# Operations of the sort and the row sums placed between dependent node steps on VectorE

**Trace summary.** One profiled execution on the slowest core, in us unless ns is written; L12 is line 12 of the kernel. 1 busy time (PEld: TensorE's weight loads), 2 busy tenths in 40 slices (PEclk: granted clock), 3 DMA queues, 4 the chain that ended last, 5 costly groups with the idle time before them and its releaser, 6 DMA issues. The chain is left out here.

```text
span 4922.0 us, 87068 instructions
## 1 busy us (share of the span) xinstructions
PE 3747.3 (76%) x17113; PEld 2891.5 (59%) x17114; DVE 3496.2 (71%) x11262; ACT 1864.4 (38%) x5506; POOL 3509.6 (71%) x3618
## 2 busy tenths in 40 slices
PE   3989898998989898999987466666666666666665
PEld 2766666666667666666665355555555555555554
DVE  8888888888888888888886555556556565566554
ACT  2333333333333333333332244444444444444443
POOL 2777777777777777777773577777777777777775
PEclk8999999999999999999998688888888888888887
DMA  3666666666666656566666344444444444644443
GB/s 121 170 174 167 173 163 168 165 166 165 165 167 164 170 162 170 164 167 166 164 166 88 97 112 113 113 112 112 111 112 113 112 112 113 109 113 112 111 113 84
DMA packets 546632, 679.29 MB, mean 138 GB/s; under 512 B 341874, under 2 KB 379360, under 8 KB 546222
## 3 DMA queue, kind: packets, MB, share of 16 engines
q0 software_dynamic: 172416, 464.26, 35.6%
q1 hardware_dynamic: 359216, 201.09, 15.7%
q10 hardware_dynamic: 14976, 13.69, 0.8%
HBM read 648.41 MB, written 29.43 MB: 138 GB/s over the span
## 5 line engine op out<-in xcount | busy, mean ns | idle before, releaser
L752 POOL DMA_INDIRECT rows<-in_x,picked x1785 | 1759.9, 986 | 651.2 <-issue 458.9
L1660 POOL DMA_INDIRECT nbr<-nodetab,nbr_idx x1700 | 1613.4, 949 | 528.8 <-issue 505.4
L798 PE MATMUL bank<-rows,hot 128*128 128x320 f32 x3570 | 1228.7, 443 | 5.4 <-DVEq L1329 5.4
L783 PE MATMUL bank<-w_edge,feats 128*128 128x258 f32 x3264 | 1002.3, 397 | 222.8 <-ACT bank L925 207.0
L925 ACT COPY bank<-b_edge 128x258 f32<-128x258 f32 x1635 | 610.5, 378 | 1350.0 <-DVE unused L1153 1349.5
L1690 PE MATMUL bank<-nbr,w 128*128 128x258 f32 x3400 | 1030.8, 467 | 97.8 <-ACT w L1733 95.6
L1722 ACT ACTIVATE w<-off,logit 128x128 f32<-128x128 bf16 x1700 | 523.7, 388 | 1204.7 <-DVE logit L1793 1204.7
L1690 PEld LDWEIGHTS bank<-nbr,w 128*128 128x128 f32 x3400 | 791.7, 240 | 288.2 <-ACT w L1733 136.4
L1153 DVE SCALAR_TENSOR_TENSOR unused<-bank,a_relu 128x258 bf16<-128x258 f32 x1632 | 685.3, 422 | 227.8 <-PE bank L783 199.4
L783 PEld LDWEIGHTS bank<-w_edge,feats 128*128 128x128 f32 x3264 | 571.0, 195 | 398.9 <-ACT bank L925 277.3
L1681 PE MATMUL bank<-ident,w 128*128 128x128 f32 x1700 | 288.1, 318 | 678.4 <-ACT w L1722 673.6
(11 more groups left out here) (347 smaller groups left out, 3871.1 us busy)
## 6 DMA issues: line engine op xcount, KB each, us to landing
feats<-in_edge SPq DMA_DIRECT2D x408, 256.0 KB, 2.9
rows<-in_edge SPq DMA_DIRECT2D x255, 128.0 KB
rows<-in_x,picked POOLq DMA_INDIRECT x1785
nbr<-nodetab,nbr_idx POOLq DMA_INDIRECT x1700
rows<-in_edge SPq DMA_DIRECT2D x153, 160.0 KB
nodetab<-tab ACTq DMA_DIRECT2D x52, 129.0 KB
x_blk<-in_x SPq DMA_DIRECT2D x52, 128.0 KB, 2.2
x_rows<-u_n ACTq DMA_DIRECT2D x52, 128.0 KB
```

What stands on the lines that cost most here:

```text
L752: pool.indirect_dma_start(out=rows[:, STARTS[j] + s, 0:D], out_offset=None, in_=a["x"], in_offset=bass.IndirectOffsetOnAxis(ap=picked[j][: ...
L783: mm(y, feats[:, f0 * P:(f0 + 1) * P], w_edge[:], start=False, stop=True, skip_group_check=True).then_inc(o["y_ready"], 1)
L798: ins = mm(S_PS, hot[j % HR][:, s - STARTS[j], :], rows[:, s, :], start=(s == 0), stop=(s == SA - 1), skip_group_check=True)
L1660: pool.indirect_dma_start(out=nbr[:, TOFF[u] + k, :], out_offset=None, in_=nodetab, in_offset=bass.IndirectOffsetOnAxis(ap=nbr_idx[u][:, k ...
```

**Timings so far.**

| what | before |
|---|---|
| median of 3 runs | 4923.12 us |
| profiled execution | 4923.82 us, span 4922.0 us |
| busy over the span | PE 3747.3, DVE 3496.2, POOL 3509.6, ACT 1864.4 us |
| 500 to 2500 us: PE, DVE, ACT, POOL busy | 1810.56, 1638.19, 706.96, 1463.67 us |
| granted clock, 500 to 2500 us | 0.98 of full speed |
| 500 to 2500 us: DVE h_t waits for PE | 80.6 us, 80 times |
| 500 to 2500 us: PE waits for tagged (DVE) | 21.4 us, 14 times |

**Task.**

```python
# x: 6250 x 256; 206250 edges, sorted by dst
def gnn0(nodes, edges64, senders, receivers):
    messages = concat([nodes[senders], edges64], -1) @ W_message      # 320 -> 256
    agg = segment_sum(messages, receivers)
    h = layer_norm(relu(agg) + nodes) * aggr_scale + aggr_bias
    for i in range(3):                                                # relu on the first two
        y = h @ mlp_W[i] + mlp_b[i]
        h = h + (relu(y) if i < 2 else y)
    return layer_norm(nodes + h) * out_scale + out_bias

def gnn1(x, edges128, tgt, nbr):
    h = lrelu(x @ w_W + w_b);  edge_h = lrelu(edges128 @ ew_W + ew_b)
    e = concat([h[tgt], h[nbr], edge_h], -1) @ a_W + a_b
    ex = exp(e - segment_max(e, tgt)[tgt])
    alpha = ex / segment_sum(ex, tgt)[tgt]
    return lrelu(segment_sum(alpha * h[nbr], tgt))

x = layernorm(x + gnn0(x, edge_attr_64, src, dst))
x = layernorm(x + gnn1(x, edge_attr_128, (src, dst)))
```

**Patch.** The node steps of VectorE are cut into single functions. A step no longer waits for itself; its reader waits for it, by the step's number, just before it runs. In the pass, between a step and its reader there now stands an operation of the sort, of the row sums or an edge step. For this a tag, a slot batch, two one-hot tiles of the next pass and the reading of the base move to other steps, the row sums are taken before the leaky step, and the two score reductions and the table's last step go behind the last edge step, interleaved with the splitting of the logits. The block after the last pass is computed alone, in the order of before.

```diff
@@ -1137,11 +1137,13 @@
                     v.tensor_tensor(r_rest[:], r_cur[:], r_cur[:].bitcast(BF16)[:, 1::2], ALU.subtract).then_inc(o["parts_ready"], 1)
                     v.tensor_copy(r_all[:, bass.ds(at, TILES)], r_cur[:])
                     v.tensor_copy(r_two[:, 0, :, :], upper(r_cur))
+
+                def split_rest(w):
+
                     wait_alone(dve, (o["parts_ready"], w * 2 + 1))
                     v.tensor_copy(r_two[:, 1, :, :], upper(r_rest))
                     v.tensor_tensor(r_two[:, 2, :, :], r_rest[:].unsqueeze(2).to_broadcast([P, TILES, 2]), upper(r_rest), ALU.subtract
                                     ).then_inc(o["parts_ready"], 1)
-                    wait_alone(dve, (o["parts_ready"], w * 2 + 2))

...
                 def local(p, tile):
                     wait_alone(dve, (o["base_ready"], p + 1))
+                    if not isinstance(p, int):
+                        wait_alone(dve, (o["hot_ready"], p * NB_SUMS))
                     v.tensor_scalar(rel[:], dst_f[:, bass.ds(tile, SA)], base_cur[:, 0:1], None, ALU.subtract
                                     ).then_inc(o["rel_ready"], 1)
-                    wait_alone(dve, (o["rel_ready"], p + 1))

...
                 def one_hot(p, j):
                     if not isinstance(p, int):
                         dve.wait_ge(o["summed"], p * NB_SUMS + (j - HR + 1 + SUM0))
+                    if j == 0:
+                        wait_alone(dve, (o["rel_ready"], p + 1))
                     shape = [P, SUMS[j], P]
...
                 NDV = 16
-                count = [0]
-
-                def step(d, ins):
+                count, at_step = [0], {}
+
+                def step(name, ins):

                     count[0] += 1
+                    at_step[name] = count[0]
                     ins.then_inc(nx["dve"], 1)
-                    wait_alone(dve, (nx["dve"], d * NDV + count[0]))
-
-                def measure(d):
-                    step(d, v.bn_stats(stats[:], u2[:]))
+
+                def behind(d, name):
+                    wait_alone(dve, (nx["dve"], d * NDV + at_step[name]))
+
+                def statistics(d, of):
+                    behind(d, of)
+                    step("stats", v.bn_stats(stats[:], u2[:]))
+
+                def variance(d):
+                    behind(d, "stats")
                     v.bn_aggr(mv[:], stats[:]).then_inc(nx["var"], 1)
+
+                def centre(d, n, scale):
+                    wait_alone(dve, (nx["var"], d * 3 + n + 1))
+                    step("centred", v.scalar_tensor_tensor(u2[:], u2[:], mv[:, 0:1], row[scale], ALU.subtract, ALU.mult))

...
                 def out_norm(d):
-                    scaled(d, 1)
-                    step(d, v.scalar_tensor_tensor(u2[:], u2[:], mv[:, 0:1], row["out_scale"], ALU.subtract, ALU.mult))
-                    step(d, v.scalar_tensor_tensor(u2[:], u2[:], rstd[:, 0:1], row["out_bias"], ALU.mult, ALU.add))
-                    step(d, v.tensor_tensor(u2[:], u2[:], x_blk[:], ALU.add))
-                    measure(d)
+                    behind(d, "rstd")
+                    step("out_norm", v.scalar_tensor_tensor(u2[:], u2[:], rstd[:, 0:1], row["out_bias"], ALU.mult, ALU.add))
+
+                def add_x_again(d):
+                    behind(d, "out_norm")
+                    step("res_sum", v.tensor_tensor(u2[:], u2[:], x_blk[:], ALU.add))

                 def last_norm(d):
-                    scaled(d, 2)
+                    behind(d, "rstd")
                     dve.wait_ge(nx["p"], d)
                     v.tensor_scalar(x1_cur[:], u2[:], mv[:, 0:1], rstd[:, 0:1], ALU.subtract, ALU.mult).then_inc(nx["x1"], 1)

-                def table(d):
+                def hidden_sum(d):
                     dve.wait_ge(nx["hid"], d + 1)
-
+                    step("hidden", v.tensor_tensor(u2[:], ND[:, 0:D], row["w_b"], ALU.add))
+
+                def leaky(d):
+                    behind(d, "hidden")
                     dve.wait_ge(nx["tab_out"], d * 16)
-                    step(d, v.tensor_tensor(u2[:], ND[:, 0:D], row["w_b"], ALU.add))
-                    step(d, v.scalar_tensor_tensor(tab[:, 0:D], u2[:], SLOPE, u2[:], ALU.mult, ALU.max))
-                    step(d, v.tensor_tensor_reduce(u2[:], tab[:, 0:D], row["a_nbr"], 1.0, 0.0, ALU.mult, ALU.add,
-                                                   tab[:, D:D + 1]))
-                    step(d, v.tensor_tensor_reduce(u2[:], tab[:, 0:D], row["a_tgt"], 1.0, 0.0, ALU.mult, ALU.add,
-                                                   p_cur[:]))
+                    step("leaky", v.scalar_tensor_tensor(tab[:, 0:D], u2[:], SLOPE, u2[:], ALU.mult, ALU.max))
+
+                def score_nbr(d):
+                    behind(d, "leaky")
+                    step("nbr", v.tensor_tensor_reduce(u2[:], tab[:, 0:D], row["a_nbr"], 1.0, 0.0, ALU.mult, ALU.add,
+                                                       tab[:, D:D + 1]))
+
+                def score_tgt(d):
+                    behind(d, "nbr")
+                    step("tgt", v.tensor_tensor_reduce(u2[:], tab[:, 0:D], row["a_tgt"], 1.0, 0.0, ALU.mult, ALU.add,
+                                                       p_cur[:]))
+
+                def table_ready(d):
+                    behind(d, "tgt")
                     v.memset(stats[:], 0.0).then_inc(nx["tab"], 1)
                     assert count[0] == NDV, count[0]

-                node = {5: add_x, 7: first_norm, 12: residual(0), 15: residual(1), 18: residual(2), 21: out_sum, 23: out_norm, 25: last_norm,
-                        30: table}
...
                             tile = tile_at(dve, p + 1)
                         if kk == 3:
                             find(p, at)
-                        if 4 <= kk < 7:
-                            totals(p, kk - 4)
-                        if kk in (7, 8):
-                            in_lane(p, kk - 7, at)
+                        if kk == 4:
+                            totals(p, 0)
+                        if kk == 5:
+                            add_x(p)
+                            totals(p, 1)
+                            statistics(p, "in_sum")
+                        if kk == 6:
+                            variance(p)
+                            totals(p, 2)
+                            centre(p, 0, "aggr_scale")
+                        if kk == 7:
+                            scaled(p, 0)
+                            in_lane(p, 0, at)
+                            first_norm(p)
+                        if kk == 8:
+                            in_lane(p, 1, at)
                         if kk in (9, 10):
                             up_to_here(p, kk - 9)
                         if kk in (12, 13):
@@ -1285,26 +1345,51 @@
                             rank_of(p)
                         if kk == 17:
                             rank_pairs(p)
-                        if kk in (18, 21, 26, 28):
-                            slots(p, (18, 21, 26, 28).index(kk))
-                        if kk in (17, 20, 25):
-                            tag_keys(p, (17, 20, 25).index(kk))
+                            tag_keys(p, 0)
+                        if kk == 18:
+                            slots(p, 0)
                         if kk in hot_at:
                             one_hot(p, hot_at[kk])
-                        if kk in node:
-                            node[kk](p)
-                        if kk == 22:
+                        if kk in (12, 15, 18):
+                            residual(p, (12, 15, 18).index(kk))
+                        if kk == 20:
+                            tag_keys(p, 1)
+                        if kk == 21:
+                            out_sum(p)
+                            slots(p, 1)
+                            statistics(p, "out_sum")
                             base_of(p + 1)
                             go_on(p)
+                            variance(p)
+                        if kk == 22:
+                            centre(p, 1, "out_scale")
                         if kk == 23:
+                            scaled(p, 1)
                             local(p + 1, tile)
+                            out_norm(p)
+                            one_hot(p + 1, 0)
+                            add_x_again(p)
                         if kk == 24:
-                            one_hot(p + 1, 0)
-                        if kk == 27:
+                            statistics(p, "res_sum")
+                            tag_keys(p, 2)
+                            variance(p)
+                        if kk == 25:
                             one_hot(p + 1, 1)
+                            scaled(p, 2)
+                            slots(p, 2)
+                            last_norm(p)
+                        if kk == 28:
+                            slots(p, 3)
                         if kk == 30:
+                            hidden_sum(p)
                             take_sums(p)
```

(85 more changed lines are left out.)

**Effect.** The changed kernel takes 4961.35 us (median of 8 runs, 4952.97 to 4968.31) against 4921.02 us for the kernel before (8 runs). The profiled execution has a span of 4961.5 us.

A forecast was written before the change was run, and what follows sets the result against it. TensorE and VectorE were taken to set the fused stage's pace in turns. VectorE entering each pass nearly 2 us earlier saves 0.5 to 1 us, times 51 passes, 25 to 50 us: 4888 us, range 4835 to 4930.

The forecast's parts named there:

- Dependent pairs broken up: VectorE in the fused stage: an independent step starts after 0.35 us, a dependent one after 0.52; about 0.18 us saved per pair.
- ten pairs: Broken pairs between the out sum and the last normalisation in each pass, put at 1.9 us a pass.
- TensorE's wait for the sort's tagged tiles: TensorE's wait for tagged, 21.4 us in forty passes, taken away because VectorE enters the next pass nearly 2 us earlier.
- The hidden product as a limit: From x1 to the hidden product, 3.3 us do not shrink; VectorE waits, starting the hidden sum only about 0.6 us sooner.
- The later table step: The table's last step comes 2.9 us after the hidden sum begins instead of 2.3; TensorE's 2.79 us stop ends after it.
- another gain: The hidden sum starting about 0.6 us sooner in each pass, nearly cancelled by the later table step.
- The strongest other side: Later table step delays TensorE's restart 0.5 us each pass, nothing won elsewhere: 4948 us; slower by over 0.2% had chance 0.13.

**Why the prediction was wrong.**

Forecast: 4888 us, in a range of 4835 to 4930, most likely faster. Measured: 4961.35 us, slower by 0.8%.

**The main cause of the result.** The new order on VectorE makes a pass of the fused stage 1.7 us shorter when TensorE's clock stays up, and the long fall of that clock, which comes with it, makes the pass 2.8 us longer. In every pass of the changed kernel from 500 to 2500 us the clock is at 1.2 GHz for 6.8 us, around TensorE's restart after its 3.14 us stop at the start of the pass. An early pass without a fall took 48.4 us, the later ones 51.2 us with the same 219 matrix instructions, against 50.18 us in the kernel before. The proof: six matrix products of constants, whose result nobody reads, put into that stop, with VectorE's order unchanged, held the clock at full speed and gave 48.37 us a pass and 4858.01 us in all.

**The clock taken as given.** The prediction did not mention TensorE's clock and so priced its falls at nothing, though the granted clock of 0.98 stood in the table of the kernel before. This is the step that failed. The clock measured 0.93 after the change. The Trainium skill, page "TensorE: Matmul & The Clock Gate", section "HAM oscillation — how this bites in real kernels" (HAM is its name for the hardware that sets TensorE's clock), describes a kernel in which TensorE waits for a DMA once in each tile of its loop and starts each tile at the lower clock. The trace agrees on the pattern, with a wait for ScalarE in place of a DMA: one fall in each pass, and a granted clock of 0.52 over the 6.8 us around a restart.

**Dependent pairs broken up: right in kind, too small in size.** The prediction expected VectorE to save time by not waiting between dependent steps, and priced the whole at 0.5 to 1 us a pass. (Its ten pairs, at 0.52 less 0.35 us each, make 1.7 us and not the 1.9 it wrote; that changes little.) With the clock held at full in both orders, the new one took 48.37 us a pass and the old one 50.10, a gain of 1.73 us. The mis-sized term is TensorE's wait for the sort's tagged tiles, taken as 0.5 us a pass from the 21.4 us that it had in forty passes. With the clock held it is 1.5 us in each pass of the old order and nothing in the new one. In the kernel before, the falls of the clock had hidden most of it: 26 of the forty passes had a fall and no such wait, the other 14 the wait and no fall, and both kinds took 50.1 us (51.4 and 51.5 us in the two passes whose fall lasted 6.8 us).

**The hidden product as a limit: right.** The prediction said that VectorE would wait for the product behind the hidden sum. It waits 1.0 us in each pass, where it had not waited.

**The later table step: its delay right, its price wrong in sign.** The change also moves the table's last step behind the row sums, an edge step and the split of the logits. The prediction said that it would start 2.9 us after the hidden sum instead of 2.3 and lengthen TensorE's stop; it starts 2.81 us after it instead of 2.24, and the stop grew from 2.79 to 3.14 us. The prediction counted that delay as a loss that cancels another gain. But the same move lets VectorE end its last work of the pass 2.88 us after the hidden sum instead of 4.15. With these steps moved alone in the kernel before, the wait for tagged was gone and a pass without a fall took 48.90 us instead of 50.11: the move is the larger part of the gain. The total did not show it (4919.38 us), because a pass with a fall of 3.4 us now took 50.59 us. In the changed kernel, with these steps put back alone, all passes took 49.4 us, whether with a short fall or with none, and the kernel 4883.3 us. That is 78 us less than the changed kernel, because its long falls were gone.

**The strongest other side** was put at 4948 us, by a delay of 0.5 us a pass. The sign was that of the measurement and the mechanism was not: with the clock up, the later step came with shorter passes, and the loss came with the falls.

**Why the falls are long here.** The stop's length does not settle it: with the table's last steps moved alone in the kernel before the stop was 3.3 us and the falls were of 3.4 us, and an early pass of the changed kernel (205.6 to 254.0 us) had a stop of 3.15 us and no fall at all. The Trainium skill, page "TensorE: Matmul & The Clock Gate", section "What's actually happening", says that the hardware judges TensorE's activity in windows that run freely and do not restart with the kernel; the trace agrees, since equal stops were followed by no fall, a short one or a long one. The clock records show what does go with the length: when the fall starts against TensorE's restart. From 500 to 2500 us the 39 long falls of the changed kernel start 0.8 to 1.0 us before the restart, and the two long ones of the kernel before 0.6 and 0.7 us before it. All short falls start later than that: 0.1 to 0.2 us before the restart with three matrix products more in mid pass, 0.5 to 1.4 us behind it with one product more. The changed kernel's pass, with its fall, lasts 51.2 us, and the next fall comes 51.2 us after the last, so each meets the restart at the same moment. One product more, which lengthened a pass without a fall by only 0.4 us, moved that moment and broke this up: falls of 3.4 us in 23 of 40 passes, 49.65 us a pass, and 4896.68 us, 65 us faster with more work. With three more the one pass without a fall took 49.6 us, and a short fall in every pass brought it to 51.20 us again. No run moves the fall's moment and nothing else, so that the moment is the cause is not shown. It also stays open whether the clock draws the pass to 51.20 us or the two sums meet there by chance.

**Where the totals come from.** Between 500 and 2500 us a pass is 1.02 us longer, or 51 us over fifty passes. The first seven passes, the first three of which had a short fall or none, cost only 2.6 us more (353.4 against 350.8 us) in place of 7. The last two, where both kernels are slower, cost 1.3 us more in place of 2. The loop starts 3.5 us sooner (first row-sum step at 155.5 against 159.0 us), and the last stage after it is 3 us shorter, which leaves about the 40 us measured.

**What to carry to other kernels.**

Where TensorE stops once in each pass of a loop, look at its granted clock around the restart before pricing a change on another engine, and price the pass with a fall and without: here it took 51.2 and 48.4 us with stops of the same length. To learn what a new order is worth, compare both orders with the stop filled by matrix products of constants, so that the clock is full in both; here that turned a loss of 40 us into a gain of 61 us (4858.01 against 4918.76 us). A small wait in the profile of before may be small only because a slower clock hides it. And an equal total can hide two changes that cancel: with the table's last steps moved alone, passes of 48.90 and 50.59 us stood in place of an even 50.1. Sort the passes by what the clock did in them.

**What the runs showed of the hardware.**

The falls of TensorE's clock can keep step with the kernel's loop: all falls from 500 to 2500 us came 51.2 us apart, and the pass took 51.20 us, both in the changed kernel, whose pass without a fall took 48.4 us and whose falls lasted 6.8 us, and with three matrix products more, 49.6 us without a fall and falls of 3.4 us. Between the two, with one product more, the falls came 51.2 or 99.0 us apart and the kernel was faster than with either (4896.68 against 4961.35 and 4976.19 us).

What a fall costs depends on the slack behind it: 3.4 us at 1.2 GHz cost nothing in the kernel before (50.11 us with and without) and 1.7 us with only the table's last steps moved (50.59 against 48.90 us); 6.8 us cost 2.8 us in the changed kernel.

Six matrix products of constants a pass, 2.8 us in the trace, removed every fall from 500 to 2500 us, with stops of up to 0.7 us left ahead of edge steps in the new order and 1.4 us in the old. Stops of 2.5 us, once a pass, were still followed by falls, in 24 of 41 passes of the changed kernel with its table steps put back.
